# A three-round graph GRU on one core: reordered VectorE steps, deeper rings and an earlier copy in the dense stages

**Trace summary.** How to read it: one execution, slowest core, us unless ns; L and a number is a source line. 1 busy time by engine, 2 the same in 40 slices (tenths; PEclk the granted TensorE clock), 3 DMA queues, 4 the chain that set the end, 5 groups by cost and what they waited for, 6 DMA issues and landing times. The chain is left out here.

```text
span 1820.7 us, 28121 instructions
## 1 busy us (share of the span) xinstructions
PE 1444.8 (79%) x6458; PEld 1060.4 (58%) x6458; DVE 1428.5 (78%) x3317; ACT 944.3 (52%) x1948; POOL 770.5 (42%) x704
## 2 busy tenths in 40 slices
PE   2896999999089969999959978867987883288883
PEld 1443666666066746666648856646875662277773
DVE  3777899999878858889957758985886997566774
ACT  1222888888165546666623335642334663356562
POOL 3773777000000067730000048860006885777775
PEclk9765999999589989999979989988998997555566
DMA  5995566444133346654444447865646885332220
GB/s 142 310 301 170 144 177 170 137 141 127 58 121 144 120 128 177 175 157 149 149 117 158 164 125 222 234 179 146 211 160 194 235 236 141 71 85 70 74 66 25
DMA packets 218956, 278.20 MB, mean 153 GB/s; under 512 B 27687, under 2 KB 183049, under 8 KB 218879
## 3 DMA queue, kind: packets, MB, share of 16 engines
q1 hardware_dynamic: 188255, 234.49, 41.7%
q0 software_dynamic: 22176, 33.12, 8.1%
q10 hardware_dynamic: 8448, 9.74, 1.8%
HBM read 171.52 MB, written 87.25 MB: 142 GB/s over the span
## 5 line engine op out<-in xcount | busy, mean ns | idle before, releaser
L180 POOL DMA_INDIRECT src_h<-h_table,src_row x198 | 234.0, 1182 | 668.7 <-POOLq L141 609.0
L736 PE MATMUL all_gates<-w_h,all_h_t 97*128 97x288 f32 x1572 | 427.9, 409 | 0.0
L736 PEld LDWEIGHTS all_gates<-w_h,all_h_t 97*128 97x128 f32 x1572 | 280.4, 192 | 56.4
L795 ACT ACTIVATE all_rz<-all_gates 128x576 f32<-128x576 f32 x262 | 170.4, 650 | 104.9 <-PE all_gates L736 98.7
L180 POOL DMA_INDIRECT dst_h<-x_edge,dst_row_idx x99 | 128.1, 1294 | 182.8 <-POOLq L141 152.9
L736 PE MATMUL edge_gates<-w_h,edge_h_t 97*128 97x288 f32 x594 | 196.6, 413 | 0.0
L740 PE MATMUL edge_gates<-w_f,edge_agg_t 97*128 97x288 f32 x594 | 195.5, 412 | 0.0
L795 ACT ACTIVATE edge_rz<-edge_gates 128x576 f32<-128x576 f32 x99 | 64.3, 650 | 198.9 <-PE edge_gates L740 193.7
L859 DVE TENSOR_TENSOR all_pre_n<-all_gates,all_rz 128x288 f32<-128x288 f32 x262 | 119.3, 455 | 52.7 <-ACT all_rz L795 48.1
L751 ACT ACTIVATE all_h_t<-all_turn 96x384 f32<-96x384 f32 x262 | 124.2, 474 | 22.5 <-PE all_turn L714 21.6
L740 PEld LDWEIGHTS edge_gates<-w_f,edge_agg_t 97*128 97x128 f32 x594 | 114.9, 193 | 32.4
(11 more groups left out here) (212 smaller groups left out, 2999.2 us busy)
## 6 DMA issues: line engine op xcount, KB each, us to landing
h_table<-all_h_new SPq DMA_DIRECT2D x130, 288.0 KB, 2.3
x_rows<-in_x SPq DMA_DIRECT2D x65, 288.0 KB
all_h_in<-in_x SPq DMA_DIRECT2D x65, 288.0 KB
all_h_in<-h_table SPq DMA_DIRECT2D x65, 288.0 KB
edge_v_in<-src_h SPq DMA_DIRECT2D x48, 288.0 KB
edge_goes_on<-goes_on SPq DMA_DIRECT2D x48, 288.0 KB
all3b_h_in<-h_table SPq DMA_DIRECT2D x33, 288.0 KB
all3b_x_in<-in_x SPq DMA_DIRECT2D x33, 288.0 KB
```

The costliest lines, as they stand in the source:

```text
L180: yield lambda t=t: nc.gpsimd.indirect_dma_start(dest[:, t] if len(dest.shape) == 3 else dest[:, t:t + 1], None, table, bass.IndirectOffse ...
L736: last = nc.tensor.matmul(gates[par][:, j, 0:G3], h_t[par][:, P * j:P * (j + 1)], w_h[:], start=True, stop=True)
L795: nc.scalar.activation(rz[:, k], gates[k % 2][:, :, C:G3], ACTF.Sigmoid).then_inc(rz_ready, 1)
```

**Timings so far.**

| what | value |
| --- | --- |
| time, median of 3 executions | 1818.1 us (1817.62, 1818.1, 1901.23) |
| profiled execution, own time | 1822.4 us |
| span of the profiled execution | 1820.7 us |
| TensorE busy | 1444.8 us (79%) |
| VectorE busy | 1428.5 us (78%) |
| ACT busy | 944.3 us (52%) |
| GpSimd busy | 770.5 us (42%) |
| granted TensorE clock, mean | 0.853 |

**Reference program.**

```python
def _gru_cell(m, h, w_ih, w_hh, b_ih, b_hh):
    gi = m @ w_ih.T + b_ih
    gh = h @ w_hh.T + b_hh
    i_r, i_z, i_n = jnp.split(gi, 3, axis=-1)
    h_r, h_z, h_n = jnp.split(gh, 3, axis=-1)
    r = jax.nn.sigmoid(i_r + h_r)
    z = jax.nn.sigmoid(i_z + h_z)
    n = jnp.tanh(i_n + r * h_n)
    return (1.0 - z) * n + z * h
...
for i in range(L):                      # L = 3
    m = x @ weight[i]
    agg = jax.ops.segment_sum(m[src], dst, num_segments=N_NODES)
    x = _gru_cell(agg, x, w_ih, w_hh, b_ih, b_hh)
```

**Change tried.** In the dense stages the rings have 12 slots instead of 8, and one buffer serves as the product, the tanh's result and the new row (`pre_n`, `n` and `h_new` are the same ring), so the wait for the store of a slot moves from the blend to the multiply. ACT copies the transposed rows of unit u+2 directly after the sigmoid of unit u, in front of the tanh, where it copied those of unit u+1 ahead of the sigmoid. VectorE does its steps in another order and further behind. Normalising runs six units ahead instead of four in `all1`. In the edge stages each of the three loads has its own semaphore; in `edge1` ACT normalises two of the three tiles of the destination rows, which VectorE did alone. Core of the diff:

```diff
 RING = 8
+DEEP_RING = 12
...
+            R = RING if edge else DEEP_RING
...
-                rz, pre_n, n, diff, h_new = ring("rz", 2 * C), ring("pre_n"), ring("n"), ring("diff"), ring("h_new")
+                rz, n, diff = ring("rz", 2 * C), ring("n"), ring("diff")
+                pre_n, h_new = (ring("pre_n"), ring("h_new")) if edge else (n, n)
...
+                v_loaded, goes_loaded = (pair_sem(s) if edge else None for s in ("v_loaded", "goes_loaded"))
...
-                NORM_AHEAD = 4
-                STORE_LAG = 6 if norm else 2
+                NORM_AHEAD = 6 if norm else 4
+                STORE_LAG = 2 if edge else 8 if norm else 4
...
                         elif edge_norm:
                             pe.wait_ge(normed_dve, u + 1)
+                            pe.wait_ge(normed_act, u + 1)
                         else:
-                            pe.wait_ge(in_loaded[k // 2], IN * (i + 1))
+                            pe.wait_ge(in_loaded[k // 2], 16 * (i + 1))
...
-                        for j in range(J):
-                            last = nc.scalar.activation(v[:, k, j:j + 1, :], v_in[:, k, j:j + 1, :], ACTF.Relu,
-                                                        bias=shift[:, j:j + 1], scale=rstd[:, j:j + 1])
+                        for first, tiles, source, dest, func in ((E_TILES, range(1, J), h_in, h, ACTF.Identity), (0, range(J), v_in, v, ACTF.Relu)):
+                            shift, rstd = (unit_of(edge_moment[:, m, first:first + E_TILES], u) for m in (SHIFT, RSTD))
+                            for j in tiles:
+                                last = nc.scalar.activation(dest[:, k, j:j + 1, :], source[:, k, j:j + 1, :], func,
+                                                            bias=shift[:, j:j + 1], scale=rstd[:, j:j + 1])
...
                     turned_out(0, 0)
+                    if not edge:
+                        turned_out(0, 1)
...
-                        nxt = ahead(i, k, 1)
-                        if exists(*nxt, units):
+                        nxt, later = ahead(i, k, 1, R), ahead(i, k, 2, R)
+                        if edge and exists(*nxt, units, R):
                             turned_out(*nxt)
                         act.wait_ge(gates_done, u + 1)
...
                         nc.scalar.activation(rz[:, k], gates[k % 2][:, :, C:G3], ACTF.Sigmoid).then_inc(rz_ready, 1)
-                        prev = ahead(i, k, -2 - TANH_STEP)
-                        if k % 2 == TANH_STEP and exists(*prev, units):
+                        if not edge and exists(*later, units, R):
+                            turned_out(*later)
+                        prev = ahead(i, k, -2 if edge else -3, R)
+                        if k % 2 == (0 if edge else 1) and exists(*prev, units, R):
                             tanh(*prev)
...
                         dve.wait_ge(rz_ready, u + 1)
-                        wait(dve, n_ready, u - RING + 1)
+                        if edge:
+                            wait(dve, n_ready, u - R + 1)
+                        elif k % 2 == 0:
+                            dve.wait_ge(stored[k // 2], OUT * i + 1)
...
-                            multiply(i, k)
-                            if k % 2 == 0:
-                                if exists(*last, units):
-                                    add_bias(*last)
-                                if exists(*older, units):
-                                    scale_diff(*older)
-                                    if add_input:
-                                        add_x(*older)
-                            else:
-                                if exists(*older, units):
-                                    blend(*older)
-                                if exists(*last, units):
-                                    take_diff(*last)
...
+                        if k % 2 == 0:
+                            there(ahead(i, k, -4, R), take_diff)
+                            there(ahead(i, k, -2, R), add_bias)
+                            return lambda: None
+                        there(ahead(i, k, -7, R), blend)
+
+                        def after():
+                            there(ahead(i, k, -5, R), scale_diff)
+                            if add_input:
+                                there(ahead(i, k, -5, R), add_x)
+
+                        return after
+
+                    def dense_body(i, k):
+                        if k % 2 == 0:
                             multiply(i, k)
+                        after = steps_beside(i, k)
+                        if k % 2:
+                            multiply(i, k)
+                        after()
```

More of the change, by code:

```diff
@@ L61, in wait, with each_unit @@
     eng.wait_ge(sem, value)
-def each_unit(eng, units, body):
-    whole = units // RING
-    for k in range(min(RING, units)):
+def each_unit(eng, units, body, ring=RING):
+    whole = units // ring
+    for k in range(min(ring, units)):
         body(0, k)
@@ L70, in each_unit, with ahead, width, exists @@
         with eng.Fori(1, whole - 1) as i:
-            for k in range(RING):
+            for k in range(ring):
                 body(i, k)
[L73 to L89, removed]
+    for u in range(max(ring, ring * (whole - 1)), units):
+        body(u // ring, u % ring)
+def ahead(i, k, d, ring=RING):
+    return i + (k + d) // ring, (k + d) % ring
+def width(i, k, units, ring=RING):
+    return 1 if isinstance(i, int) and ring * i + k == units - 1 else 2
+def exists(i, k, units, ring=RING):
+    return not isinstance(i, int) or 0 <= ring * i + k < units
 def build(nc, x, src_col, dst_col, dst_next_col, dst_tile, dst_tile_before, dst_back, dst_back_after, src_tab, rank_tab,
@@ L101, in dense_rows, with rows @@
     def dense_rows(table, first=0):
-        def rows(i, k, w):
-            u = RING * i + k
+        def rows(u, w):
             start = LAST_DENSE_ROW if isinstance(u, int) and first + u == DENSE_UNITS - 1 else (first + u) * U
@@ L631, in load @@
                     def load(i, k):
-                        if not exists(i, k, units):
+                        if not exists(i, k, units, R):
                             return
-                        done, w = in_loaded[k // 2], width(i, k, units)
-                        sp.dma_start(flat_all(h_in, k, w), h_source(i, k, w)).then_inc(done, 16)
+                        done, w = in_loaded[k // 2], width(i, k, units, R)
+                        sp.dma_start(flat_all(h_in, k, w), h_source(R * i + k, w)).then_inc(done, 16)
@@ L643, in load_x @@
                     def load_x(i, k):
-                        if x_source is not None and exists(i, k, units):
-                            w = width(i, k, units)
-                            sp.dma_start(flat_all(x_in, k, w), x_source(i, k, w)).then_inc(x_loaded[k // 2], 16)
+                        if x_source is not None and exists(i, k, units, R):
+                            w = width(i, k, units, R)
+                            sp.dma_start(flat_all(x_in, k, w), x_source(R * i + k, w)).then_inc(x_loaded[k // 2], 16)
@@ L666, in body @@
                             return
-                        prev = ahead(i, k, -STORE_LAG)
-                        if exists(*prev, units):
+                        prev = ahead(i, k, -STORE_LAG, R)
+                        if exists(*prev, units, R):
                             refill = (prev[0] + 1, prev[1])
-                            if x_source is not None and exists(*refill, units):
-                                sp.wait_ge(n_and_x, RING * prev[0] + prev[1] + 2)
+                            if x_source is not None and exists(*refill, units, R):
+                                sp.wait_ge(n_and_x, R * prev[0] + prev[1] + 2)
                                 load_x(*refill)
                             store(*prev)
-                        if exists(i + 1, k, units):
-                            u = RING * i + k
+                        if exists(i + 1, k, units, R):
+                            u = R * i + k
                             if norm:
@@ L687, in body @@
                             load(i + 1, k)
-                    each_unit(sp, units, body)
+                    each_unit(sp, units, body, R)
                     end = units - 1 - (units - 1) % 2
                     for a in range(end + 2 - STORE_LAG, end + 2, 2):
-                        store(*ahead(0, 0, a))
-                    for k in range(0, RING, 2):
-                        sp.wait_ge(stored[k // 2], OUT * len(range(k, units, RING)) + 1)
+                        store(*ahead(0, 0, a, R))
+                    for k in range(0, R, 2):
+                        sp.wait_ge(stored[k // 2], OUT * len(range(k, units, R)) + 1)
                 @block.gpsimd
@@ L716, in turn_unit @@
                         if edge:
-                            if edge_norm:
-                                pe.wait_ge(normed_act, u + 1)
+                            if not edge_norm:
```

(133 more changed lines are left out.)

64 lines of the change are left out of this document (29 added, 35 removed).

**After the run.** New time over old: 1.0042, so close to no change.

Over 20 executions each the kernel takes 1832.27 us after the change and 1821.9 us before; the ratio is 1.0042, with a 95% interval of 1.0023 to 1.0061. It became slower, by about 8 us. The ratio compares the means without the one slow execution of 1901.23 us (1831.5 against 1823.9 us); the medians lie 10.4 us apart. The profiled executions stand at spans of 1829.8 and 1820.7 us.

A forecast was written before the change was run, and what follows sets the result against it. VectorE was taken to bound the first and third dense stages, TensorE's wait for ACT's copy to slow the second. Terms -22, -12, -5, +6 and -4 gave -37 us: 1780 us expected, from 1745 to 1815.

The forecast's parts named there:

- Second stage: Second dense stage: copy before the tanh removes TensorE's 0.80 us wait in each of 66 pairs, about -22 us.
- The 0.35 us a pair: Second dense stage: part of TensorE's 0.80 us wait per pair taken as truly lost to the matmuls.
- First stage: First dense stage, some 280 us: a new VectorE order can only close the 1.25 per cent idle, -5 us.
- Third stage: Third dense stage, two parts, some 280 us: VectorE's idle 3.3 per cent and transfer ends hidden by rings of 12, -12 us.
- Drains: Dense stages' ends: VectorE finishes seven units behind instead of five, +6 us over four stages.
- Edge stages: Edge stages: loads waited for separately, -4 us.
- First edge stage: First edge stage: TensorE's 42.8 us wait is its start; ACT, given two more tiles, nears TensorE's pace; nothing counted.
- The way to slower that was named: Dense stages stay at VectorE's pace; ACT paces first edge stage, 33 times up to 0.7 us plus drains: 1845 us; slower 0.04.

**Why the prediction was wrong, and where it was right.**

The prediction was 1780 us, 37 us faster; the kernel became 0.4% slower (ratio 1.0042; medians 1832.27 and 1821.9 us). The main cause: in the two dense stages of round 3 GpSimd, which gathers rows for the next stage (99 gathers beside each), ends the stage and not VectorE, and VectorE's steps with two SBUF inputs, now without idle time between them, hold the gathers up. While VectorE worked, the gathers' spacing rose from 1.51 and 1.60 us to 1.85 and 1.87, and the next stage then began 42 and 39 us after VectorE's end where it had been 6.5 and 11 us. With nothing changed but the bias of these two stages read from PSUM, so that one more of VectorE's steps has a single SBUF input, the spacing fell to 1.35 us, the waits to 3.3 and 4.7 us, and the kernel to 1757.85 us, 3.8% faster than before.

Step by step:

- Second stage, "-22 us, until TensorE itself or VectorE is full": right. The stage went from 281.4 to 255.6 us; TensorE's weight load no longer waits for the copy, and TensorE is busy 98.14 of 100 us. The 0.35 us a pair that the forecast multiplied was an estimate without a row, and no run separates the copy's place from the rings and the new order.
- First stage, "-5 us": right, -3.8 us; VectorE was nearly full and is full now.
- Third stage, "-12 us": the step that failed. The forecast took VectorE's idle 3.3 per cent as all that could change, and so took VectorE's end for the stage's end. VectorE's own part was even better than forecast: it ended 10.4 us sooner in the first half of the stage and 8.0 us in the second. (It had been 155.8 and 160.6 us long, 316 us together and not "some 280".) But the window of 100 us from which the 3.3 per cent were read has GpSimd at 81.10 us with 63 instructions, and with 0.30 us of issue before each that engine was full too. Before the change GpSimd already came in last, by little: the last gather's data landed 3.0 us before VectorE's end in the first half and 0.9 us after it in the second, and the DRAIN of 8.13 us behind them ended after every other engine's work. The next stage began 6.5 and 11 us behind VectorE's end; with the gathers left out, and no such DRAIN, it was 3.3 and 4.7 us. So a faster VectorE could not shorten this stage while the gathers kept their spacing, and as it held them up longer, the two halves became 25.1 and 19.9 us longer.
- Drains, "+6 us": right. From TensorE's last transposes to VectorE's last step the four dense stages took 11.0, 10.9, 13.2 and 13.3 us before and 11.7, 11.7, 14.8 and 15.2 us after, 5.0 us more together.
- Edge stages, "-4 us" for loads that are waited for one by one: right, -2.3 and -1.7 us in the second and third.
- First edge stage, "I count nothing": a term set too low, it gained 6.3 us. Whether that comes from the split loads or from ACT's share of the rows no run separates. That TensorE's wait of 42.8 us was the start of the stage and not its pace was right (43.9 us after).
- The way to slower that was named, ACT setting the pace of the first edge stage, did not come about; the slowdown came from an engine that the prediction did not speak of.

Two other readings fell. That the DMA engines were overloaded: with a third of the input's refill the DMA share was 0.69 instead of 0.80 and the gathers' spacing stayed at 1.86 us, while with the bias in PSUM the gathers were faster at a share of 0.85. That the loss lay outside round 3: with only round 3's two dense stages put back as they were the kernel took 1787.01 us, ratio 0.9791 (0.9756 to 0.9825). Three things were not settled. The 5.4 us of the attention stage, which differs among profiles of the same code, have no account. With only the two dense stages of round 3 put back, the rings, the order and the copy went back together, so that it is the order that hurts is read from the timelines and not tested alone. And idle time and steps with an input in PSUM are not the only places where a gather gets through: in the second dense stage after the change 28 of 28 gathers got through at the boundary between two steps with two SBUF inputs that follow each other without a gap, in round 3's dense stages 6 of 63 (before the change 79 of 86). What decides it stays open.

**What to carry to other kernels.**

Before an engine is packed tighter, look at who else ends the stage: add the issue time to the busy time of the engine that works beside it, and compare where its last instruction, its data and its closing DRAIN (8.13 us here) stand with the end of the stage. An engine can be full at 81% in the window's row. Where GpSimd issues gathers beside VectorE, do not go by VectorE's busy share alone: look at how long each gather takes (0.95 us alone) and at which of VectorE's steps it ends. In round 3 after the change almost only steps with an input in PSUM and idle time let gathers through, two openings in each pair of units of 4.07 us; one constant operand put into a free PSUM bank gave a third, at no cost in VectorE's time, and turned +0.4% into -3.8%. The count of openings alone does not give the spacing: in the second dense stage, with two such steps in 3.62 us, it was 1.43 us.

**What the runs showed of the hardware.**

A gather's instruction on GpSimd, 0.95 us alone, was held for 7.42 us in the first half of the third stage and 8.22 us in the second, while VectorE drained with nothing but instructions with two SBUF inputs; in the first half it came through 0.83 us after the first gap between them. There GpSimd got no turn between instructions that follow each other without a gap. That is not so everywhere: in the second dense stage, 17 gathers of 1.25 to 1.49 us each ended 0.9 us after the second of two such instructions had begun. The Trainium skill, page "SBUF — State Buffer", section "SBUF: two separate sides", says that "whichever of" the two "starts first gets the pair for the whole instruction". The second stage agrees as far as the gather's side goes; in the drain of the third the wait lasted not for one instruction but for the whole unbroken row.

VectorE hardly lost anything: its bias addition took 746 and 750 ns beside the gathers and 739 and 748 with no gathers. A step with two SBUF inputs that began at 1101.89, inside a gather that ran until 1102.44, took 0.75 us as always; that a gather under way blocks such a step, as that sentence of the Trainium skill would have it, is not seen here.

The page "DMA: Bandwidth & Descriptors" of the Trainium skill, section "SWDGE vs HWDGE vs iDMA", puts this interference down to VectorE's two-port performance modes; here float32 instructions of 128x576 with two SBUF inputs did it, and the same addition with one input in PSUM did not. In the first half of the third stage 28 gathers began inside that addition; they took 2.07 us in the median with both inputs in SBUF, and 0.94 to 0.95 with one in PSUM.
